# ScalarE's order in the plain steps: the four copies of the mix ahead of the two exps of the softmax

### Which function is being tuned?

```python
def local_attention(q, k, v):          # 16 heads of 64, windows of 32 tokens
    bk2, bv2 = (look(bk), look(bv))    # each window sees itself and the one before
    sim = jnp.einsum('bhwie,bhwje->bhwij', bq, bk2) * QK_SCALE
    sim = jnp.where(mask, -jnp.finfo(sim.dtype).max, sim)
    attn = jax.nn.softmax(sim, -1)
    return jnp.einsum('bhwij,bhwje->bhwie', attn, bv2)
...
for i in range(DEPTH):                 # DEPTH = 6
    x = attn_layer(shift_tokens(x), Wqkv[i], q_scale[i], k_scale[i], Wo[i]) + x
    x = ffn_layer(shift_tokens(x), ln_g[i], ln_b[i], W1[i], b1[i], W2[i], b2[i]) + x
```

### What does the change do?

In the plain steps ScalarE's program has its four `place` calls ahead of the two `exp` calls; they stood behind them. The fourth step's own order is left as it is. No instruction is added or taken out, and every wait stays with its instruction.

```diff
                     else:
+                        if l2:
+                            for w in range(TILES):
+                                place(w)
                         if l1:
                             exp(0)
                             exp(1)
-                        if l2:
-                            for w in range(TILES):
-                                place(w)
```

### What does the profiler show before the change?

How to read it: one execution, slowest core, us unless ns; L and a number is a source line. 1 busy time by engine, 2 the same in 40 slices (tenths; PEclk the granted TensorE clock), 3 DMA queues, 4 the chain that set the end, 5 groups by cost and what they waited for, 6 DMA issues and landing times. The chain is left out here.

```text
span 3993.5 us, 89944 instructions
## 1 busy us (share of the span) xinstructions
PE 3423.0 (86%) x30722; PEld 2468.4 (62%) x30722; DVE 3311.8 (83%) x6545; ACT 2781.7 (70%) x5468; POOL 2372.7 (59%) x2204
## 2 busy tenths in 40 slices
PE   5777599898988988988988989898889898898995
PEld 3445466666666666666666666666666666666664
DVE  7998788888888888888888878888788888888884
ACT  4555477777767776777776777777767776777774
POOL 2333466665666665666666656666566565566661
PEclk9999799999999999999999999999999999999997
DMA  1000100000100000100000100000100000000000
GB/s 52 1 0 0 40 23 0 0 0 2 28 2 0 0 0 5 25 2 0 0 0 5 26 2 0 0 0 5 25 2 0 0 1 5 3 1 0 0 1 22
DMA packets 29134, 27.90 MB, mean 7 GB/s; under 512 B 8597, under 2 KB 26307, under 8 KB 27619
## 3 DMA queue, kind: packets, MB, share of 16 engines
q1 hardware_dynamic: 28898, 24.85, 2.5%
HBM read 22.75 MB, written 2.10 MB: 6 GB/s over the span
## 5 line engine op out<-in xcount | busy, mean ns | idle before, releaser
L1180 POOL TENSOR_TENSOR b_qk<-b_qk,b_other 128x512 f32<-128x512 f32 x768 | 966.5, 1280 | 418.4 <-DVE b_other L907 418.4
L1187 POOL TENSOR_TENSOR b_qk<-b_qk,b_inv 128x512 f32<-128x512 f32 x768 | 776.9, 1043 | 438.7 <-DVE b_inv L962 438.7
L1290 PE MATMUL b_mix<-b_y,b_wvo 128*128 128x128 f32 x6144 | 778.6, 281 | 41.7 <-ACT b_y L1059 41.7
L1290 PEld LDWEIGHTS b_mix<-b_y,b_wvo 128*128 128x128 f32 x6144 | 733.0, 196 | 76.0 <-ACT b_y L1059 76.0
L911 DVE TENSOR_REDUCE b_ss<-b_sq 128x8 f32<-128x512 f32 x768 | 519.6, 679 | 181.3 <-ACT b_sq L1040 164.2
L1040 ACT ACTIVATE b_sq<-b_proj 128x512 f32<-128x512 f32 x768 | 456.6, 599 | 261.2 <-DVE b_other L907 255.4
L905 DVE TENSOR_TENSOR b_qk<-b_proj,b_table 128x512 f32<-128x512 f32 x768 | 518.9, 676 | 47.4 <-PE b_proj L1239 15.5
L907 DVE TENSOR_TENSOR b_other<-b_proj,b_table 128x512 f32<-128x512 f32 x768 | 520.5, 678 | 0.0
L1253 PE MATMUL b_turned<-ident,b_qk 128*128 128x128 f32 x3072 | 430.7, 285 | 65.6 <-ACT b_y L1059 49.8
L1195 POOL TENSOR_TENSOR b_prob<-b_prob,b_total 128x512 f32<-128x512 f32 x384 | 414.4, 1100 | 108.6 <-DVE b_total L991 108.6
L1253 PEld LDWEIGHTS b_turned<-ident,b_qk 128*128 128x128 f32 x3072 | 364.3, 146 | 166.8 <-issue 80.0
(11 more groups left out here) (208 smaller groups left out, 6144.9 us busy)
## 6 DMA issues: line engine op xcount, KB each, us to landing
b_wqk<-in_Wqkv_dram SPq DMA_DIRECT2D x6, 1024.0 KB, 5.3
b_wvT<-in_WvT_dram SPq DMA_DIRECT2D x6, 512.0 KB, 7.3
b_wo<-in_Wo_dram SPq DMA_DIRECT2D x6, 512.0 KB, 9.3
a_xin<-in_xT_dram SPq DMA_DIRECT2D x1, 2048.0 KB, 7.9
a_xtok<-in_x_dram SPq DMA_DIRECT2D x8, 256.0 KB, 6.7
out_dram<-c_tok SPq DMA_DIRECT2D x8, 256.0 KB, 2.3
b_wqk<-in_W_dram SPq DMA_DIRECT2D x6, 341.0 KB, 3.1
b_qk_scale<-in_qk_scale_dram SPq DMA_DIRECT2D x6, 128.0 KB, 5.3
```

Source lines behind the costliest of these rows:

```text
L1180: pool.tensor_tensor(qk[:, i, j, :], qk[:, i, j, :], other[:, j, :], ALU.add).then_inc(rope_summed.sem, 1)
L1187: pool.tensor_tensor(x, x, inv[:, i, 8 * j:8 * j + 8].unsqueeze(2).to_broadcast([P, 8, DH]), ALU.mult).then_inc(normed.sem, 1)
L1290: mm = pe.matmul(mix[:, 0, 0:P], wvo[:, 2 * c + h, :], y[:, c, h, :], start=(h == 0 and c == 0), stop=(h == 1 and c == PAIRS - 1))
```

### How fast was the old version?

| what | value |
|---|---|
| median of 3 runs | 3995.28 us (3989.98 to 3996.04) |
| the profiled execution, its time / span | 3995.32 us / 3993.5 us |
| granted TensorE clock, mean | 0.96 |
| PE busy | 3423.0 us (86%) |
| VectorE (DVE) busy | 3311.8 us (83%) |
| ScalarE (ACT) busy | 2781.7 us (70%) |
| GpSimd (POOL) busy | 2372.7 us (59%) |

### Faster or slower?

Slower: a run takes 8.3% more time than it did.

The kernel after the change takes 4326.43 us (4315.21 to 4329.27), the kernel before, run beside it, 3995.66 us. The ratio is 1.083, with a 95% interval of 1.0815 to 1.0845: 331 us slower, where 250 us were forecast, and above the range of 4200 to 4280 us.

The account below looks back on a forecast made before the run. The prediction took VectorE as the engine without slack, with ScalarE's exps on its path. It summed 3995 + 270 (late exps) - 21 (payback) to about 4245 us, range 4200 to 4280.

Parts of the forecast that it names:

- The late exps: Plain steps: copies ahead on ScalarE start the exps 1.86 us later, idling VectorE before its sums; 145 times, 270 us.
- The payback of 0.43 us ahead of each feed-forward step: Step before the feed-forward: the residual's copy ends before the rotation, no longer delaying the next square; 48 x 0.43 = 21 us.
- The failed step: Whole kernel: only late exps and payback change the time, 3995 + 270 - 21; no term for TensorE's clock.
- The way to the other side: Plain steps: earlier head maps pull the next mix forward 1.9 us, copies fit ScalarE's idle time; about 3975 us; faster 0.02.

### Why the prediction had the direction right and the size too small

**The main cause of the 331 us is that the softmax's exps start about 1.8 us later in each plain step, because the four copies of the mix, 2.05 us together, for which nobody on the path waits, now run ahead of them on ScalarE; that alone costs 236 us.** The other 95 us are TensorE's clock, which falls to half in the idle time that this opens. VectorE's wait for the exps went from 108.2 to 457.1 us. With two of the four copies ahead the kernel took 4081.3 us, 88 us more than before; with only the copies' wait for the mix ahead of the exps, and the copies behind, 4004.5 us, 12 us more. So it is the copies' own time and not the wait.

**The late exps, forecast as 145 x 1.86 = 270 us: right in kind, and nearly in size.** With TensorE's clock kept up by added matmuls the sums wait (386.3 - 108.2) / 144 = 1.93 us in a plain step. The forecast had taken its 1.86 us from the copies' 2.05 us less the 0.19 us by which the mix ends ahead of the exps. The interval itself grew by 1.66 to 1.77 us, and all the intervals that lead to plain steps by 262 us.

**The payback of 0.43 us ahead of each feed-forward step, 21 us in all: right, a little small.** The interval from the third step to the fourth shrank from 19.34 to 18.70 us in a steady sequence, and by 26 us over the kernel, since the copy of the residual no longer stands ahead of the next square. The two terms make 249 us, and 236 us were measured with the clock kept.

**The failed step: that nothing else would change, so that the sum went by durations at the full clock.** The sum had no term for TensorE's clock, which put its price at nothing without a reason. The prediction saw VectorE's new idle time and left out that TensorE, which waits for the next squares, inherits it. In a typical plain step of the changed kernel TensorE stands idle for 2.06 us, then the granted clock falls to half, and a projection matmul takes 0.63 us where it took 0.39 us; in all 515 us of the attention layers run at half clock, against 157 us before. The copies, the exps and the sums now all start from the end of the mix, so slow matmuls push them directly. Three groups of rows show it: the mix's last matmuls (L1261), the subtraction (L983) and, after the change, the next reciprocal (L991). In the kernel before:

```profile
2044.70 0.59 PE L1261 MATMUL b_mix<-b_probT,b_keys 32*128 32x512 f32 x2
2044.76 1.28 DVE L983 TENSOR_TENSOR b_prob<-b_scores,b_top 128x512 f32<-128x512 f32 x2
```

After the change, in a step at full clock throughout:

```profile
2043.85 0.59 PE L1261 MATMUL b_mix<-b_probT,b_keys 32*128 32x512 f32 x2
2043.91 1.28 DVE L983 TENSOR_TENSOR b_prob<-b_scores,b_top 128x512 f32<-128x512 f32 x2
...
2048.39 0.25 DVE L991 RECIPROCAL b_total<-b_total 128x16 f32<-128x16 f32 x1
```

And after the change, in a step with a stretch at half clock in it:

```profile
2139.09 1.28 DVE L983 TENSOR_TENSOR b_prob<-b_scores,b_top 128x512 f32<-128x512 f32 x2
...
2139.75 0.59 PE L1261 MATMUL b_mix<-b_probT,b_keys 32*128 32x512 f32 x2
...
2144.28 0.25 DVE L991 RECIPROCAL b_total<-b_total 128x16 f32<-128x16 f32 x1
```

At full clock the mix ends 0.75 us ahead of the subtraction's end, before the change (2045.29 and 2046.04) as after it (2044.44 and 2045.19). With the half clock it ends only with the subtraction (2140.34 and 2140.37). The next reciprocal follows the mix's end by 3.95 and 3.94 us all the same, so what the mix loses the step loses. In the old order the exps waited for the subtraction alone, and the mix's slack would have taken most of this up; that is argued and not shown, as before the change only one of the 95 second and third steps of a sequence holds half clock, and after it 85. Filling the gap with six matmuls that nobody reads brought the time from 4326.4 to 4228.5 us and the half clock to 123 us: 95 us of the loss are the clock's.

The Trainium skill, "TensorE: Matmul & The Clock Gate", section "HAM oscillation — how this bites in real kernels", describes a loop whose waits let the clock fall so that each pass begins slow, and names as one cure a loop order that does all its matmuls before the next wait, so that TensorE keeps the full clock. This trace agrees with the first, with 125 stretches at half clock after the change, 34 before and 24 with the gaps filled; the cure by loop order was not tried here. The Trainium skill, on the same page, section "Terms", takes half of the time at half clock as the penalty; by that an estimate for the 515 - 123 = 392 us that the added matmuls took away is 196 us. Measured were 95 us, so the measurement decides.

**The way to the other side didn't come.** It said that copies that end earlier let TensorE map the heads earlier, and could pull the next mix forward. The head map does start earlier, 1.65 us ahead of the reciprocal (2125.42 and 2127.07) where it stood 1.24 us behind it (2048.70 and 2047.46), but the next projections still wait for the squares. That wait of TensorE in the kernel after:

```profile
PE b_proj L1237 <- ACT b_sq L1040: 333.9, 279, 4.0
```

and in the kernel before:

```profile
PE b_proj L1237 <- ACT b_sq L1040: 25.9, 57, 4.0
```

How small a gap leaves the clock alone was not tried for by itself, and why ten of the 95 second and third steps kept the full clock behind as long a gap stays open.

### What carries over to other kernels?

An engine's idle time ahead of an instruction is room for other work only from the moment at which that work can start: here ScalarE was idle for 1.65 us ahead of the exps, but the copies became ready 0.19 us before that idle time ended. When a change opens an idle stretch on the engine that sets the pace, look at which engines inherit it; if TensorE does, price its next matmuls at both levels of the clock, and ask whether they have slack in the new order. Where a reorder can't be avoided, keeping TensorE busy in the gap, even with work that nobody reads, can give part of the time back.

### What was not expected of the hardware?

Work added to the changed kernel made it 98 us faster (4326.43 to 4228.45 us): the added matmuls lie in time that was idle, and what they buy is the clock of the matmuls behind them. And the loss isn't in proportion to its cause: two copies ahead of the exps cost 88 us at a mean granted clock of 0.963, four cost 331 us at 0.924, and 236 us with the clock kept at 0.965.
